# Attention: the lowered queries made by TensorE and ScalarE in place of VectorE

## The edit

TensorE begins the bank of the turned maxima with a product of the identity and the queries (128x512), and adds the turned maxima to it. ScalarE copies the bank over the queries, which VectorE did as a subtraction. As the maxima are now added, the keys' extra row holds -1 in place of 1. In ScalarE's order the two copies of job x stand ahead of the last exponentials of job z.

```diff
@@ turn_maxes (TensorE)
+                mm(bank[WORK[p]][:], ident_bf[:], job.qT(p), start=True, stop=False)
                 for gi in range(G):
                     last = mm(bank[WORK[p]][:, gi * T:(gi + 1) * T], maxes[p][:, gi, :], ident_bf[:],
-                              start=True, stop=True)
+                              start=False, stop=(gi == G - 1))
                 last.then_inc(S("max_turned"), 1)
@@ ScalarE
+            def keep_lowered(job, p):
+
+                act.wait_ge(S("max_turned"), job.done(p))
+                sc.activation(job.qT(p), bank[WORK[p]][:].rearrange("q (g t) -> q g t", g=G), ACT.Copy
+                              ).then_inc(S("qm_ready"), 1)
...
                 if early:
                     keep_high(w, "k")
                     keep_high(w, "q")
+                if x:
+                    keep_lowered(x, 0)
+                    keep_lowered(x, 1)
                 if z:
                     exps_of(z, 1, 2)
@@ VectorE
-            def lower_queries(job, p):
-
-                dve.wait_ge(S("max_turned"), job.done(p))
-                qf = job.qT(p)
-                v.tensor_tensor(qf, qf, bank[WORK[p]][:].rearrange("q (g t) -> q g t", g=G), ALU.subtract
-                                ).then_inc(S("qm_ready"), 1)
...
-                if x:
-                    lower_queries(x, 0)
-                    lower_queries(x, 1)
                 if y:
                     row_maxes(y, 0, 0)
...
-            v.tensor_copy(pad_row["k"][:], is_max[0:QUARTER, :].broadcast_to([QUARTER, G * 2 * T])).then_inc(S("pads_ready"), 1)
+            v.tensor_scalar(pad_row["k"][:], is_max[0:QUARTER, :].broadcast_to([QUARTER, G * 2 * T]), -1.0, None, ALU.mult
+                            ).then_inc(S("pads_ready"), 1)
```

## The program it belongs to

```
energy = einsum('bqhd,bkhd->bhqk', q, k)
attn   = softmax(energy / sqrt(D), axis=-1)
out    = einsum('bhqk,bkhd->bqhd', attn, v)
```

## Baseline

| what | value |
|---|---|
| median of 3 runs | 416.44 us (414.49 to 416.66) |
| profiled execution, its time | 415.12 us |
| profiled execution, its span | 413.3 us |
| TensorE, busy | 245.8 us (59%) |
| VectorE, busy | 278.4 us (67%) |
| ScalarE, busy | 161.8 us (39%) |
| GpSimd, busy | 193.4 us (47%) |
| attention jobs | from about 20 to 134 us of the span |
| granted TensorE clock, 20 to 41 us | 1.00 |
| the same, 53 to 135 us | 0.50 |

### One profiled run, no edit

How to read it: one execution, slowest core, us unless ns; L and a number is a source line. 1 busy time by engine, 2 the same in 40 slices (tenths; PEclk the granted TensorE clock), 3 DMA queues, 4 the chain that set the end, 5 groups by cost and what they waited for, 6 DMA issues and landing times.

```text
span 413.3 us, 8542 instructions
## 1 busy us (share of the span) xinstructions
PE 245.8 (59%) x2850; PEld 191.8 (46%) x2851; DVE 278.4 (67%) x1307; ACT 161.8 (39%) x304; POOL 193.4 (47%) x265
## 2 busy tenths in 40 slices
PE   1556567776674528996046728678766862773241
PEld 1334455454563426885013617567655751662101
DVE  1267885775644397210455499999999998445876
ACT  2113555654552103332013746537554661041530
POOL 5005667777794047765133156457555642101002
PEclk9999855555555555999555775666588665555655
DMA  8523355523000002561300000000000000000001
GB/s 242 166 80 90 91 167 192 167 69 73 25 29 29 25 12 71 154 191 57 108 0 0 2 2 1 2 2 2 0 0 0 0 2 0 0 2 1 0 0 51
DMA packets 21491, 21.74 MB, mean 53 GB/s; under 512 B 4687, under 2 KB 16569, under 8 KB 21331
## 3 DMA queue, kind: packets, MB, share of 16 engines
q1 hardware_dynamic: 20435, 19.44, 15.7%
q0 software_dynamic: 1024, 1.89, 1.5%
HBM read 14.64 MB, written 6.90 MB: 52 GB/s over the span
## 4 chain that ended last, share of the span: by engine, by line
DVE 45%; PE 26%; DMA 10%; issue 7%; ACT 4%; POOL 4%; SPq 2%; DVEq 0%; POOLq 0%; ACTq 0%
DVE hT L1725 13%; DVE best L1723 10%; DMA q_dram<-low_q 4%; PE bank L917 3%; PE bank L930 3%; DVE max L1417 3%; DMA qT<-q_dram 3%; PE bank L720 3%; PE bank L759 2%; DMA wa<-pack_a 2%; POOL parts_all L519 2%; PE bank L962 2%; PE bank L866 2%; SPq L424 1%; DVE h_max L1833 1%
## 5 line engine op out<-in xcount | busy, mean ns | idle before, releaser
L519 POOL TENSOR_TENSOR parts_all<-probs_all 128x512 bf16<-128x512 f32 (+1 forms) x32 | 32.6, 1037 | 30.4 <-ACT probs_all L1170 30.0
L1417 DVE TENSOR_REDUCE max<-bank 128x4 bf16<-128x512 f32 (+1 forms) x64 | 34.6, 586 | 17.7 <-PE bank L766 17.6
L1725 DVE MATCH_REPLACE8 hT<-best,hT 128x96 f32<-128x96 f32 x192 | 44.0, 243 | 0.0
L759 PE MATMUL bank<-qT,kT 32*128 32x128 bf16 (+1 forms) x256 | 19.9, 303 | 29.0 <-DVE max L1417 18.4
L519 POOL TENSOR_TENSOR parts_all<-probs_odd 128x512 bf16<-128x512 f32 (+1 forms) x32 | 32.4, 1037 | 7.7 <-ACT probs_odd L1170 7.6
L1025 PE MATMUL bank<-wa,kept 128*96 128x128 f32 x64 | 13.4, 380 | 34.4 <-DVE kept L1735 34.4
L1723 DVE MAX8 best<-hT 128x8 f32<-128x96 f32 x192 | 32.9, 244 | 0.0
L570 POOL TENSOR_TENSOR rstd<-var,neg_half 128x4 f32<-128x4 f32 x8 | 8.2, 1028 | 50.8 <-DVE var L1646 50.8
L759 PEld LDWEIGHTS bank<-qT,kT 32*128 32x128 bf16 (+1 forms) x256 | 12.5, 145 | 36.1 <-issue 28.3
L1170 ACT ACTIVATE probs_odd<-bank 128x512 f32<-128x512 f32 (+1 forms) x32 | 17.3, 590 | 27.4 <-PE bank L759 27.4
L1034 PE MATMUL bank<-vw,hid 96*32 96x17 f32 x512 | 24.3, 216 | 5.6 <-ACT hid L1301 5.6
(11 more groups left out here) (307 smaller groups left out, 770.2 us busy)
## 6 DMA issues: line engine op xcount, KB each, us to landing
w_in<-w SPq DMA_DIRECT2D x16, 256.0 KB, 3.2
qT<-q_dram SPq DMA_DIRECT2D x8, 256.0 KB, 2.7
wb<-pack_b SPq DMA_DIRECT2D x1, 1405.5 KB, 5.9
q_dram<-high_q SPq DMA_DIRECT2D x16, 64.0 KB
kT<-k_dram SPq DMA_DIRECT2D x4, 256.0 KB, 2.8
y_dram<-x3T_all SPq DMA_DIRECT2D x2, 512.0 KB, 5.5
xb_dram<-x_all SPq DMA_DIRECT2D x16, 64.0 KB, 1.6
got_all<-y_dram SPq DMA_DIRECT2D x2, 512.0 KB, 4.3
```

The costliest lines, as they stand in the source:

```text
L519: g.tensor_tensor(p_low[p][j][0:job.K], probs[p][j][0:job.K], p_high[p][j][0:job.K], ALU.subtract).then_inc(S("probs_ready"), 1)
L759: last = mm(bank[2 + j % 2][0:e.K, gi * T:(gi + 1) * T], e.kT(ep)[rows, gi, :], e.qT(ep)[rows, gi, :], start=True, stop=True)
L1417: v.tensor_reduce(maxes[p][:, :, 32 * j + MAXROW], bank[j % 2][:, 0:G * job.K].rearrange("q (g k) -> q g k", g=G), AX.X, ALU.max).then_inc ...
L1725: step = v.match_replace(work[p][:, i, :], best[p][:, r, i, :], src[:, i, :], TAKEN)
```

## Timing with the edit

Change in run time: +0.70%.

The kernel became slower. The median of 13 runs is 417.74 us (414.24 to 419.54) against 415.20 us (411.70 to 416.66) for 13 of the kernel before. The ratio is 1.0070, with a 95% interval of 1.0037 to 1.0103: about 2.9 us more. The profiled execution took 418.33 us, with a span of 416.5 us. Executions more than 1.5% above the fastest of the same kernel are left out of every ratio.

The account below looks back on a forecast made before the run. Transfers through memory were taken to set the pace in most attention stages. A gain of 0.3 us and losses of 0.2 and 0.85 us summed to 0.75 us slower, near 417.2 us, with 414.0 to 419.3 in 8 of 10 cases.

Parts of the forecast that it names:

- the likeliest case: Whole kernel: time within 0.5% of the kernel before, chance 0.6; faster by over 0.5% had 0.17, slower 0.23.
- ScalarE's copies fit into idle time: ScalarE ahead of an earlier job's last exponentials: two 128x512 copies, about 1.18 us a job, where it mostly waits.
- The feared case: ScalarE, in order, holds back exponentials and high parts behind each copy, about 0.59 us in seven stages: 420.6 us.
- VectorE's saving is worth nothing where a load starts a stage: Most attention stages: TensorE waits for the queries' load, so work moved inside these waits costs and saves nothing.
- Two stage starts put down to the subtraction: Two TensorE waits, 0.8 us each at most, taken for coincidence with a load's landing.
- the first stage would gain 0.3 us: At 30.85 us: subtractions (1.29 us) ahead of the next maxima go, scores start 0.43 us later; gain 0.3 us.
- a product takes half the time in the early stages, 0.2 us: At 39.77 us, second half's turn on the path: 0.2 us lost, a product taking half its low-clock time at 2.4 GHz.
- the last stage loses 0.85 us: At 113.21 us: both turns on the path at the low clock, TensorE the limit; 0.85 us lost.
- the losses of single places add up to the loss of the whole: Three places on the path, at 30.85, 39.77 and 113.21 us, sum to 0.75 us slower for the kernel.

## Looking back

### Why the prediction was off in size

The forecast was a small loss, 0.75 us, with 417.2 us as the likeliest time and a kernel within 0.5% as the likeliest case. Measured were 417.74 us and a loss of 0.70% (0.37 to 1.03%), about 2.9 us. The direction was right, and the range held the time; but the loss was about four times the sum, and 0.70% lies outside the likeliest case, though the interval reaches into it. That 417.2 came so near 417.74 is partly luck: it was counted from 416.44 us, the median of three executions, and from 415.20 us the same sum gives about 416.0 us.

**The main cause.** TensorE's added product of identity and queries (512 columns, 0.43 us each, two a job) made the kernel slower, because it stands between TensorE's inputs and the scores that every other engine waits for. With the product left out and ScalarE's copies kept, the kernel took 0.9998 of the time before (0.9966 to 1.0031). With the product kept and VectorE making the copies, it took 1.0093 (1.0058 to 1.0129). So the product alone accounts for the loss. Where on the path it arises the traces show only in part: in the last job's stage the two products lengthen the path by 0.86 us; how the rest comes about stays partly open.

**That ScalarE's copies fit into idle time: right.** They took 0.597 us each, where 0.590 was read from exponentials of that size. ScalarE's waits for scores ahead of the odd half's exponentials shrank from 26.9 to 18.5 us. The feared case, copies that delay the exponentials and the stores up to 420.6 us, did not occur: with the copies alone no time was lost.

**That VectorE's saving is worth nothing where a load starts a stage: right.** Two stage starts put down to the subtraction were taken for landings of a load. After the change, with the subtraction gone, the chain shows the load there itself. VectorE's wait for scores rose from 17.6 to 29.6 us, by more than the 10.3 us that its work fell. The plainest sign is the kernel with VectorE relieved, ScalarE copying and no product: it was as fast as before (0.9998), so VectorE's saving was worth nothing over the whole kernel.

**That the first stage would gain 0.3 us: wrong, and the largest miss.** Both subtractions (1.29 us) left the path, but the next scores now stand behind two products. The maxima started 0.42 us later on the clock of the trace, 0.54 us against the first maxima. The term was -0.3 and measured +0.54 us. With the subtractions gone from VectorE and no product on TensorE they started 0.34 us earlier than before (0.31 us against the first maxima): that was the gain within reach. The two products took 0.85 us of TensorE there (products and turns 1.86 us, the turns alone 1.01 us), where the forecast had 0.43 us for them, and so turned the gain into a loss.

**That a product takes half the time in the early stages, 0.2 us: mis-sized.** The granted clock is recorded as 1.00 there, which is the level of 2.4 GHz, and the sum halved 0.43 us for it. In the trace after, the products follow their neighbours by 0.43 us at 31.11 us (recorded clock 1.00) and at 114.58 us (recorded clock 0.50) alike. That is 512 / 0.43 = 1.2 columns a ns at both. The stretches, kernel after:

```profile
30.00:32.00 2.00, 1.90 (x14) 1.18 (x16) 0.00 (x0) 0.60 (x2) 0.00 (x0) 1.00 0.07 12
...
114.50:116.30 1.80, 1.80 (x13) 1.05 (x13) 0.00 (x0) 1.10 (x3) 1.74 (x2) 0.50 0.18 52
```

The kernel before could have shown it. Its eight turns there, from the timeline of 28 to 33 us:

```profile
30.22 1.01 PE L741 MATMUL bank<-ident_bf,max 128*128 128x128 bf16 x8 [1.02 <-DVE low_q L1403]
```

They kept TensorE busy for 1.01 us, near the 0.85 us at the low clock and not half of it. The Trainium skill, page "TensorE: Matmul & The Clock Gate", section "Wait — 56ns, not 53.3ns?", states 426.7 ns from start to start for 512 columns at 1.2 GHz and 215.7 ns at 2.4 GHz. By that the trace, with 0.43 us, has the lower level in both stretches, whatever the record says. At the second stage's turn the term was 0.2 us and measured 0.5 us.

**That the last stage loses 0.85 us: right.** Two turns took 0.85 us before and 1.71 us after, with TensorE the limit throughout.

**That the losses of single places add up to the loss of the whole: not borne out.** The three places (first maxima behind the turns, second stage's turn, last job's turns) sum to 0.54 + 0.50 + 0.86 = 1.9 us, near the 2.3 us by which attention ended later, but the losses didn't simply run through to its end. After the second of them the trace is 0.92 us behind the kernel before. At a start of scores behind a load further on it is only 0.25 us behind (67.14 against 66.89 us); a store on the path had taken 5.00 us where it took 5.55 us before. At a later such start it is 1.59 us behind (91.95 against 90.36 us). The largest single piece of that is a queries' load of 3.83 us at 87.87 us, where the kernel before had at most 2.8 us for any. The last turns start 1.37 us behind (114.58 against 113.21 us), add their 0.86 us and leave it 2.23 us behind (116.29 against 114.06 us). So in this trace transfers first hid most of the early losses, and the stages that start with a load then added 1.1 us.

The long load took 3.5 to 3.9 us in all four traces with the product and 2.5 us in the one with ScalarE's copies and no product; what stretches it was not found, and that the product does is not shown.

The remaining 0.9 us between the two spans arose behind attention, where the change touches nothing, and goes along with a lower granted clock (0.63 against 0.65). In the six traces of all kernels this stretch took 276.2 to 281.4 us at 0.66 to 0.62, the shortest with the product made twice and the longest with the product and VectorE's copies, so 0.9 us is within its scatter.

### What to carry to other kernels

An addition folded into a matmul is free only if TensorE has slack at that place: ask which engine the stage's next consumers wait for, and count the columns of the added product as time in front of them. Moving work off the engine with the highest busy share gains nothing when that engine then only waits longer: here it gained nothing even where TensorE received none of the work (0.9998). To price a matmul, take it from the start-to-start times of rows in the same stretch, not from the recorded clock.

### What the runs showed of the hardware

- A recorded granted clock of 1.00 in the first 48 us did not come with the fast pace: bf16 products of 512 columns took 0.43 us there, as at 0.50. Later the record does go with the pace: four fp32 products of the output projection took 0.71 us at a granted clock of 0.95 (at 104 us in the kernel that makes the product ahead of the wait for the maxima) and 1.22 us at 0.50 (at 105.8 us in the changed kernel). The Trainium skill, page "TensorE: Matmul & The Clock Gate", section "Seeing it yourself", says that trace events of this clock have been unreliable on trn2; the first 48 us agree with it.
- A whole execution's mean granted clock can't be compared by itself either: ten of the compared executions of the kernel before have 0.78 to 0.80 and took 413.4 to 416.7 us, others with 0.65 to 0.67 took 412.6 to 417.1 us.
- More TensorE work can go along with a higher granted clock: with the product made twice the granted clock from 68 to 105 us was 0.63 instead of 0.50, and the means of its compared executions were 0.67 to 0.69 against 0.64 to 0.67 with one product. The kernel, at 1.0076, was not clearly slower than with one product at 1.0070. That the added work raised the clock is not shown.
- Mean granted clocks of 0.78 to 0.80 were seen only without the product: in 10 of 27 compared executions of the kernel before and 4 of 11 with the product left out, and in none of 39 with it (at most 0.69). They don't explain the loss: the kernel before took 414.8 us on average in those ten and 415.1 us in the other 17.
